# Attention quads weighed one step later, the halo rows normalised beside the last pairs, and the residual added by TensorE, in a fused attention and routed feed-forward kernel

## The chip, the cores and the metric

The kernel runs as one program on all 8 cores of one Trainium2 chip. Each core computes half of one batch row, and no core waits for another. The time is device microseconds (us) of the slowest core. A core has TensorE for matrix products, VectorE, ScalarE, GpSimd and SyncE, and each runs its own instructions strictly in the order of the program; they wait for each other by semaphores. In the rows TensorE is PE (its weight loads are PEld), VectorE is DVE, ScalarE is ACT, GpSimd is POOL and SyncE is SP.

## The reference

Four rows of 512 tokens with 128 channels pass through causal attention with 16 heads of 8 channels, and then through a feed-forward layer in which each token takes one of nine paths:

```python
q, k, v = (x @ W + b for W, b in ((Wq, bq), (Wk, bk), (Wv, bv)))   # 16 heads of 8
attn = softmax(where(causal, q @ k.T / sqrt(8), -inf)) @ v
x = layernorm(x + attn @ Wo + bo)

mixed = mix[0] * x[t - 1] + mix[1] * x[t] + mix[2] * x[t + 1]      # neighbours in time
h = einsum('bsd,pdm->bspm', mixed, W1) + b1                        # 9 paths of 32
paths = einsum('bspm,pmd->bspd', h, W2) + b2
path = argmax(tanh(mixed @ Wo1 + bo1) @ Wo2 + bo2)
x = layernorm(layernorm(x + paths[path]) * gamma + beta)
```

## The kernel before

A core owns 256 queries (two segments of 128) and holds all 512 keys. The mixing of neighbours needs the attention output of two more tokens, one on each side; these two are the halo. Their attention is computed apart, in small products of all heads at once (`halo_scores`, `halo_turn`, `halo_weigh`, and `hout` and `hind` on VectorE).

The heads go in 8 pairs and 4 quads (a quad is two pairs). Queries and keys are split into three bf16 parts each, so that bf16 products keep the accuracy of f32. The rows of the first four pairs come from selecting products on TensorE (`select`), those of the last four through DRAM (`write_k`, `write_q`, `read_k`, `read_q`).

The order is written out by hand as ten steps. In step `s` TensorE computes for pair `s` the scores with queries on the partitions (`max_second`, L674 and L676, into the two banks `second`; `max_first`, L688 and L689, into the bank `first_b`). VectorE takes the row maxima of them (L449, L453), GpSimd splits these in three bf16 parts (L290 to L293), TensorE turns them into rows in the bank `spare` (`shift_rows`, L702) and VectorE adds them to the queries' rows (L463). In step `s` TensorE also computes for pair `s - 2` the scores with keys on the partitions, now with the maximum subtracted (`wide_fill`, L717 and L720, and `narrow_fill`, L730 to L732). ScalarE takes their exponentials into `probs` (L373, L378). The causal mask is always a product of the identity with a mask, added to the block on the diagonal.

A quad is weighed (`weigh`, L741, f32, four heads side by side) in steps 4, 6 and 8: the wide part between the narrow fills of the two heads, the narrow part behind them. All these go to the bank `out_b`. ScalarE takes the result (`take_out`, L384), TensorE turns it (`turn_out`, L764) into the bank `spare`, which it shares with the shift rows, so it also waits until VectorE has added those; VectorE divides by the row sums (`normalise_heads`, L469 and L471). The last quad is weighed behind the steps, one pair after the other, into `second` (`weigh_last`).

Behind the pairs everything is one chain: turn the last quad, normalise, turn `attn` (L843) and put the halo's two columns beside it (L845), copy to `attnT` (ScalarE, L397), multiply by Wo (L850, and L851 for the halo), add the residual (L525), statistics (L514, L517), variance (L519), its power -1/2 on GpSimd (L315), normalise (L530), turn (L857) and go into the feed-forward part. `keep_clock` (L774) issues products with no use between the links of this chain.

## Time and profile before

| | |
|---|---|
| time, median of 3 runs | 79.58 us (79.26 to 79.70) |
| the profiled execution's own time | 78.81 us |
| its span, slowest core (core 7) | 77.1 us |
| spans of cores 0 to 6 | 75.8, 75.8, 75.9, 75.7, 75.8, 75.9, 76.2 us |
| TensorE busy, core 7 | 62.3 us (81%) |
| VectorE busy | 42.6 us (55%) |
| ScalarE busy | 24.8 us (32%) |
| GpSimd busy | 21.8 us (28%) |
| chain that ended last | PE 55%, DVE 23%, issue 9%, POOL 6% of the span |

The span runs from the first to the last instruction of a core; 1.7 us of the execution's time lie around it. The 40 slices of the page cut the span in equal parts. TensorE is nearly full from about 8 to 56 us, VectorE has gaps from about 25 us on, and behind 58 us the engines take turns. TensorE's granted clock is at the lower of its two levels in two slices of core 7 between 42 and 47 us (and in the last two of the span).

### The profile page before, as it was taken

To read this page: it belongs to the slowest core of one execution; us is meant where nothing else is said; L and a number is where in the kernel's file an instruction comes from. 1 tells how busy PE (TensorE), PEld (TensorE's weight loads), DVE (VectorE), ACT (ScalarE), POOL (GpSimd) and SP (SyncE) were. 2 spreads that over 40 slices of the span, in tenths; PEclk is the share of its full clock that TensorE was granted. 3 is DMA by queue.
4 is the path that set the end of the run, shared out by engine and by line. 5 is a ranking of instruction groups with operands and counts; after the bars stand their busy time and mean duration, and the time that the engine had idled before them with its cause. 6 is when DMAs were issued, how large, how long until landed. Compare 5 with 4: busy or idle time off the path is not lost.

```text
span 77.1 us, 1683 instructions; the slowest of 8 cores (75.7 to 77.1 us)
## 1 busy us (share of the span) xinstructions
PE 62.3 (81%) x474; PEld 31.3 (41%) x474; DVE 42.6 (55%) x121; ACT 24.8 (32%) x42; POOL 21.8 (28%) x70
## 2 busy tenths in 40 slices
PE   0997797998989999989997999999898868970000
PEld 0356323444554455444544334654543616470000
DVE  2999922899793986466647202022084361459640
ACT  0606445045390634472348417501200004400000
POOL 3985246051623132122222546000004300001230
PEclk9999999999999999999999559999999999999955
DMA  0762554323521520000000000000000000000002
GB/s 0 231 71 43 166 179 128 57 79 92 125 51 26 139 60 13 0 0 0 0 0 0 0 9 0 0 0 0 0 0 0 0 0 9 0 4 0 0 0 68
DMA packets 4540, 2.99 MB, mean 39 GB/s; under 512 B 1385, under 2 KB 4180, under 8 KB 4532
## 3 DMA queue, kind: packets, MB, share of 16 engines
q1 hardware_dynamic: 3140, 2.33, 12.1%
q10 hardware_dynamic: 1392, 0.56, 2.7%
q8 instruction: 4, 0.07, 0.3%
q14 instruction: 4, 0.03, 0.2%
HBM read 1.97 MB, written 0.92 MB: 37 GB/s over the span
## 4 chain that ended last, share of the span: by engine, by line
PE 55%; DVE 23%; issue 9%; POOL 6%; ACT 1%; DVEq 1%; ACTq 1%; POOLq 0%
PE out_b L741 7%; DVE select_w L428 5%; PE first_b L774 4%; PE second L741 4%; PE second L674 4%; PE first_b L688 3%; DVE nmax L449 3%; POOL rstd L315 3%; PE narrow L730 3%; PE wide L717 3%; PE narrow L732 3%; PE first_b L689 3%; PE second L676 2%; PE spare L764 2%; PE wide L720 2%
## 5 line engine op out<-in xcount | busy, mean ns | idle before, releaser
L449 DVE TENSOR_REDUCE nmax<-second 128x2 f32<-128x1024 f32 x8 | 9.8, 1225 | 7.1 <-PE second L676 5.8
L373 ACT ACTIVATE probs<-wide 128x1024 f32<-128x1024 f32 x8 | 8.2, 1026 | 9.9 <-PE wide L720 9.9
L315 POOL TENSOR_TENSOR rstd<-varp,minus_half 128x2 f32<-128x2 f32 (+1 forms) x3 | 2.3, 762 | 22.3 <-DVE varp L519 22.3
L774 PE MATMUL first_b<-ks,identb 128*128 128x512 bf16 x33 | 8.1, 380 | 0.0
L290 POOL TENSOR_SCALAR nparts<-nmax 128x4 bf16<-128x4 f32 x8 | 2.1, 260 | 18.3 <-DVE nmax L453 18.3
L378 ACT ACTIVATE probs<-narrow 128x512 f32<-128x512 f32 x8 | 4.8, 597 | 5.3 <-PE narrow L732 5.1
L741 PE MATMUL out_b<-probs,v 128*32 128x256 f32 (+1 forms) x96 | 6.0, 373 | 0.0
L463 DVE TENSOR_TENSOR q_rows<-spare,q_rows 128x256 bf16<-128x256 f32 x8 | 3.4, 421 | 4.0 <-PE spare L702 4.0
L453 DVE TENSOR_REDUCE nmax<-first_b 128x2 f32<-128x512 f32 x8 | 5.5, 686 | 0.0
L588 PE MATMUL spare<-junk 128*128 128x512 bf16 x8 | 3.5, 596 | 1.9 <-DVE junk L418 1.9
L688 PE MATMUL first_b<-k_rows,q_rows 64*128 64x256 bf16 x16 | 4.5, 278 | 0.3
L469 DVE RECIPROCAL rden<-spare 128x8 f32<-128x8 f32 x4 | 0.8, 204 | 6.7 <-PE spare L764 6.7
L774 PEld LDWEIGHTS first_b<-ks,identb 128*128 128x128 bf16 x33 | 2.9, 98 | 3.1 <-issue 0.4
L428 DVE COPY select_w<-identb 128x48 bf16<-128x48 bf16 (+2 forms) x24 | 3.8, 435 | 0.2 <-DVE identb L421 0.2
L730 PE MATMUL narrow<-q_rows,k_rows 64*128 64x128 bf16 x16 | 3.6, 226 | 0.3
L732 PE MATMUL narrow<-mask_kq,identb 128*128 128x128 bf16 x16 | 3.7, 233 | 0.0
L689 PE MATMUL first_b<-mask_qk,identb 128*128 128x128 bf16 x16 | 3.7, 229 | 0.0
L674 PE MATMUL second<-k_rows,q_rows 64*128 64x512 bf16 x16 | 3.1, 385 | 0.5 <-POOL nparts L280 0.5
L731 PE MATMUL narrow<-q_rows,k_rows 64*128 64x128 bf16 x16 | 3.5, 221 | 0.0
L717 PE MATMUL wide<-q_rows,k_rows 64*128 64x256 bf16 x32 | 3.3, 286 | 0.0
L400 ACT ACTIVATE gate<-second,bg 32x256 f32<-32x256 f32 x1 | 0.5, 465 | 8.5 <-PE second L868 8.5
L741 PEld LDWEIGHTS out_b<-probs,v 128*32 128x32 f32 x96 | 2.5, 117 | 1.3 <-issue 0.5
(170 smaller groups left out, 115.6 us busy)
## 6 DMA issues: line engine op xcount, KB each, us to landing
k_scratch<-ks SPq DMA_DIRECT2D x3, 128.0 KB, 1.8
k_rows<-k_scratch SPq DMA_DIRECT2D x12, 32.0 KB
xT_wk<-in_xw SPq DMA_DIRECT2D x1, 320.0 KB, 3.1
w<-in_w SPq DMA_DIRECT2D x2, 144.0 KB
q_scratch<-qs ACTq DMA_DIRECT2D x1, 192.0 KB, 2.2
q_rows<-q_scratch SPq DMA_DIRECT2D x2, 96.0 KB
q_scratch<-qs ACTq DMA_DIRECT2D x1, 128.0 KB, 2.3
xb<-in_x_own SPq DMA_DIRECT2D x1, 128.0 KB
```

The lines of the kernel that those rows point to most:

```text
L373: act.activation(probs[:, h:h + 2, 0:512], wide[:, :, :], ACT.Exp, scale=scale).then_inc(s_wide, 1)
L428: dve.tensor_copy(cols, own).then_inc(s_select, 1)
L449: dve.tensor_reduce(nmax[:, pair % 2, 1, :], second[:, :, :], AX.X, ALU.max, negate=True).then_inc(s_smax, 1)
L453: dve.tensor_reduce(nmax[:, pair % 2, 0, :], first_b[:, 0, :].rearrange("r (s c) -> r s c", s=2), AX.X, ALU.max, negate=True).then_inc(s_f ...
L674: pe.matmul(second[:, s, :], q_rows[r, pair, seg(1)], k_rows[r, pair, :], start=True, stop=False)
L688: pe.matmul(first_b[:, 0, at:at + 2 * SEG], q_rows[r, pair, seg(0)], k_rows[r, pair, 0:2 * SEG], start=True, stop=False)
L689: mm = pe.matmul(first_b[:, 0, at + SEG:at + 2 * SEG], identb[:, :], mask_qk[:, :], start=False, stop=True)
L717: pe.matmul(wide[:, s, slot * OWNQ:(slot + 1) * OWNQ], k_rows[r, pair, keys(slot)], q_rows[r, pair, :], start=True, stop=slot == BEFORE)
L730: pe.matmul(narrow[:, 0, at + SEG:at + 2 * SEG], k_rows[r, pair, keys(AFTER)], q_rows[r, pair, seg(1)], start=True, stop=True)
L732: mm = pe.matmul(narrow[:, 0, at:at + SEG], identb[:, :], mask_kq[:, :], start=False, stop=True)
L741: mm = pe.matmul(dst[32 * i:32 * i + 32, cols], v[:, slot, h, :], probs[:, h % 8, at:at + cols.stop - cols.start], start=slot == BEFORE, s ...
L774: pe.matmul(dst, identb[:, :], ks[:, 0, :], start=True, stop=True)
```

## The change

The steps of the pairs stay. What changes:

- Quads: the wide part of quad 0 and 1 is weighed at the end of steps 5 and 7 and the narrow part early in steps 6 and 8; quad 2 in steps 8 and 9; the first half of quad 3 inside step 9. Each quad has a bank of its own or one that is free by then, is turned into its own bank, and the turning no longer waits for the shift rows.
- Halo: `halo_scores` moves from ahead of pair 0 to step 0. The halo's column of attention (a 2-column product), its product with Wo and its whole normalisation move out of the last chain, to steps 8 and 9 on TensorE and to a place ahead of `normalise_heads(2)` on VectorE.
- Residual: `x + bo` is multiplied by the identity into the banks of the Wo product ahead of it, and the additions on VectorE go. Statistics and normalisation read the bank.
- `max_first` has one mask product over both heads instead of two.
- Start: ScalarE zeroes `v` instead of GpSimd; all three `write_q` go from ScalarE's queue to SyncE's; `q_rest` comes ahead of the second part of `k`; some waits change places.
- `keep_clock`: 3 go and 14 become 12.
- The causal mask of the weights stays in mask products for all pairs: there is a new function `cut`, but with `CUT_PAIRS = 0` it issues nothing.

The diff, cut:

```diff
-        halo_bank, turn_bank, shift_bank = out_b[:, 0], spare[:, 0], spare[:, 0]
-        last_out, attnT_bank = second[:, 0], narrow[:, 0]
+        halo_bank, shift_bank, attnT_bank = out_b[:, 0], spare[:, 0], narrow[:, 0]
+
+        out_banks = [out_b[:, 0], out_b[:, 0], first_b[:, 0], second[:, 0]]
-        wo_banks, y_banks = [spare[:, 0], out_b[:, 0], second[:, 1]], [spare[:, 0], first_b[:, 0]]
+        wo_banks, y_banks = [wide[:, 0], wide[:, 1]], [spare[:, 0], first_b[:, 0]]
+        side_bank = second[:, 1]
...
+            sp.wait_ge(s_qf, 1)
+            write_q(sp, 0)
...
-            signal(pool.memset(v[:, :, :, :].rearrange("r n h c -> r (n h c)"), 0.0), s_pool0)
...
+            act.activation(v[:, :, :, :].rearrange("r n h c -> r n (h c)"), junk[:, :].unsqueeze(1).broadcast_to([128, SLOTS, H * 32]),
+                           ACT.Copy).then_inc(s_act0, 1)
...
             for step in range(2, STEPS):
-                if step in (5, 7, 9):
-                    take_out((step - 5) // 2)
+                if step in (6, 8):
+                    take_out((step - 6) // 2)
+                if step == 9:
+                    act.wait_ge(s_ha_mm, 1)
+                    act.activation(halo_cols(attnT), side_bank[:, 0:2], ACT.Copy).then_inc(s_ha, 1)
+                    take_out(2)
...
-            for n in range(LN_COLS):
...
                dve.tensor_tensor(res[r, n, :], wo_banks[n][r, 0:D], own_x, ALU.add).then_inc(s_res, 1)
-            moments(res, LN_COLS, 0, lambda n: (s_res, n + 1))
+            for n in range(NSEG):
+                dve.wait_ge(s_wo_mm, n + 1)
+                stat(0, n, wo_banks[n][:, 0:D])
...
             def max_second(pair):
                 if pair == 0:
-                    pe.wait_ge(s_k0sel, 1)
-                    pe.wait_ge(s_qsel, 1)
                     pe.wait_ge(s_kf, 2)
                     pe.wait_ge(s_rest, 2)
                     pe.wait_ge(s_pool0, SETUP_MASKS)
+                    pe.wait_ge(s_k0sel, 1)
+                    pe.wait_ge(s_qsel, 1)
...
-                mm = pe.matmul(first_b[:, 0, at + SEG:at + 2 * SEG], identb[:, :], mask_qk[:, :], start=False, stop=True)
+                if s:
+                    both = first_b[:, 0, :].rearrange("r (s c) -> r s c", s=2)[:, :, SEG:]
+                    mm = pe.matmul(both, identb[:, :], mask_qk[:, :].unsqueeze(1).broadcast_to([128, 2, SEG]), start=False, stop=True,
...
             def turn_out(quad):
                 pe.wait_ge(s_o, quad + 1)
-                pe.wait_ge(s_shift, min(PAIRS, 2 * quad + 5))
-                if quad:
-                    pe.wait_ge(s_norm, quad)
...
             for step in range(STEPS):
+                if step in (6, 8):
+                    weigh_narrow((step - 6) // 2)
+                if step == 9:
+                    weigh_narrow(2)
+                    pe.wait_ge(s_smax, PAIRS)
+                    pe.wait_ge(s_wide, LAST_PAIR)
+                    weigh_last(2 * LAST_PAIR - 2, (BEFORE, FIRST))
...
-                if step in (4, 6, 8):
-                    weigh_wide((step - 4) // 2)
...
+                if step == 0:
+                    halo_scores()
...
+                    weigh_wide((step - 5) // 2)
+                if step in (6, 8):
+                    turn_out((step - 6) // 2)
+                if step == 8:
+                    pe.wait_ge(s_smax, PAIRS)
+                    pe.wait_ge(s_hind, 1)
+                    pe.matmul(side_bank[:, 0:2], hout[:, :, :].rearrange("r h d -> r (h d)"), hind[:, :], start=True, stop=True).then_inc(s_ha_mm, 1)
+                    weigh_wide(2)
...
-            weigh_last(2 * LAST_PAIR - 2, range(SLOTS))
+            weigh_last(2 * LAST_PAIR - 2, (SECOND, AFTER))
             turn_out(2)
+            pe.wait_ge(s_late, 16 * LATE_LOADS)
+            pe.wait_ge(s_ha, 1)
+            pe.matmul(side_bank[0:2, 128:128 + D], halo_cols(attnT), wo[:, :], start=True, stop=True).then_inc(s_hwo_mm, 1)
...
-            keep_clock(3)
+            pe.wait_ge(s_xb, 1)
+            for n in range(NSEG):
+                pe.matmul(wo_banks[n][:, 0:D], ident[:, :], xb[:, n, :], start=True, stop=False)
             turn_out(3)
             keep_clock(5)
```

TensorE's order at the start, before, from the second parts of pair 0's rows (`ks` and `qs` are the parts of k and q, `out_b` here holds the halo's scores, `narrow` and `spare` pair 1's rows, `wide` in the first rows pair 0's) to the products of pair 0:

```order
L608 MATMUL wide<-ks,select_w 128x512
L636 MATMUL out_b<-kf,q_halo 32x512
L637 MATMUL out_b<-rows_b,halo_b 32x512
L613 MATMUL wide<-qs,select_w 128x256
L608 MATMUL wide<-ks,select_w 128x512
L602 MATMUL narrow<-rows_b,identb 128x512
L608 MATMUL narrow<-ks,select_w 128x512 x3
L613 MATMUL wide<-qs,select_w 128x256
L605 MATMUL spare<-rows_b,identb 128x256
L613 MATMUL spare<-qs,select_w 128x256 x3
L674 MATMUL second<-k_rows,q_rows 128x512 x2
```

The same place now:

```order
L651 MATMUL wide<-ks,select_w 128x512
L656 MATMUL wide<-qs,select_w 128x256
L651 MATMUL wide<-ks,select_w 128x512
L656 MATMUL wide<-qs,select_w 128x256
L645 MATMUL narrow<-rows_b,identb 128x512
L651 MATMUL narrow<-ks,select_w 128x512 x3
L648 MATMUL spare<-rows_b,identb 128x256
L656 MATMUL spare<-qs,select_w 128x256 x3
L717 MATMUL second<-k_rows,q_rows 128x512 x2
L719 MATMUL second<-mask_qk,identb 128x128 x2
L731 MATMUL first_b<-k_rows,q_rows 128x256 x2
L735 MATMUL first_b<-mask_qk,identb 128x2x128
```

The halo's two products left; the last part of pair 0's queries stands ahead of pair 1's products. The halo's products follow behind `first_b`'s mask product, ahead of the selection of pair 2.

TensorE's order around quad 0, before, from the end of step 4's wide fill (`out_b<-probs,v` is the weighing):

```order
L720 MATMUL wide<-mask_kq,identb 128x128 x2
L688 MATMUL first_b<-k_rows,q_rows 128x256
L689 MATMUL first_b<-mask_qk,identb 128x128
L730 MATMUL narrow<-q_rows,k_rows 128x128
L731 MATMUL narrow<-q_rows,k_rows 128x128
L732 MATMUL narrow<-mask_kq,identb 128x128
L741 MATMUL out_b<-probs,v 32x256 x8
L702 MATMUL spare<-identb,nparts 128x128 x2
```

And now, from the last shift rows of step 5 into step 6:

```order
L747 MATMUL spare<-identb,nparts 128x128 x2
L775 MATMUL narrow<-q_rows,k_rows 128x128
L776 MATMUL narrow<-q_rows,k_rows 128x128
L779 MATMUL narrow<-mask_kq,identb 128x128
L788 MATMUL out_b<-probs,v 32x256 x8
L717 MATMUL second<-k_rows,q_rows 128x512 x2
L719 MATMUL second<-mask_qk,identb 128x128 x2
L731 MATMUL first_b<-k_rows,q_rows 128x256
L788 MATMUL out_b<-probs,v 32x128 x8
L762 MATMUL wide<-q_rows,k_rows 128x256 x4
```

The wide weighing no longer stands ahead of the shift rows of its step, and it comes one step later; the narrow one stands ahead of step 6's wide fill.

VectorE's order behind the last shift, before:

```order
L463 TENSOR_TENSOR q_rows<-spare,q_rows 128x256
L469 RECIPROCAL rden<-spare 128x8
L471 TENSOR_TENSOR attn<-spare,rden 128x2x32
L469 RECIPROCAL rden<-spare 128x8
L471 TENSOR_TENSOR attn<-spare,rden 128x2x32
L525 TENSOR_TENSOR res<-spare,xb 128x128
L525 TENSOR_TENSOR res<-out_b,xb 128x128
L525 TENSOR_TENSOR res<-second,xb_halo 2x128
L514 BN_STATS stats<-res 128x6 x2
L514 BN_STATS stats<-res 2x6
L517 BN_AGGR mv<-stats 128x2 x2
L517 BN_AGGR mv<-stats 2x2
```

And now:

```order
L497 TENSOR_TENSOR attn<-out_b,rden 128x2x32
L532 TENSOR_TENSOR res_halo<-second,xb_halo 2x128
L533 BN_STATS stats<-res_halo 2x6
L534 BN_AGGR mv<-stats 2x2
L535 TENSOR_SCALAR varp<-mv 2x1
L537 TENSOR_SCALAR x1<-res_halo,mv,rstd 2x128
L495 RECIPROCAL rden<-first_b 128x8
L497 TENSOR_TENSOR attn<-first_b,rden 128x2x32
L495 RECIPROCAL rden<-second 128x8
L497 TENSOR_TENSOR attn<-second,rden 128x2x32
L542 BN_STATS stats<-wide 128x6 x2
L546 BN_AGGR mv<-stats 128x2 x2
```

The halo's five instructions, with GpSimd's power between the fourth and the fifth, stand ahead of the last two quads; the three additions are gone.

## Rows read from the trace of the kernel before

**Rows 1.** Windows, core 7: stretch, length, busy per engine (count), PEclk, DMA share, GB/s.

```profile
42.62:51.82 9.20, 9.05 (x93) 4.28 (x94) 1.29 (x5) 3.52 (x5) 3.28 (x17) 0.81 0.01 2
```

**Rows 2.** Windows, core 0, the same work as rows 1.

```profile
42.62:50.44 7.82, 7.67 (x93) 4.08 (x94) 1.29 (x5) 3.52 (x5) 3.30 (x17) 1.00 0.01 2
```

**Rows 3.** Timeline, core 7, start: start, length, engine, line, operation, [idle before, releaser].

```profile
9.44 1.05 PE L636 MATMUL out_b<-kf,q_halo 128*32 128x512 f32 x2
...
10.04 0.64 POOL L272 TENSOR_TENSOR qs<-q_rest,qs 128x258 bf16<-128x258 f32 x1 [1.78 <-ACT qs L341]
...
10.41 0.39 PE L637 MATMUL out_b<-rows_b,halo_b 64*32 64x512 bf16 x1
...
11.07 0.38 PE L602 MATMUL narrow<-rows_b,identb 128*128 128x512 bf16 x1
...
12.30 0.38 ACT L352 ACTIVATE q_rows<-wide 128x256 bf16<-128x256 f32 x1 [1.17 <-PE wide L613]
...
13.15 0.39 PE L674 MATMUL second<-k_rows,q_rows 64*128 64x512 bf16 x2 [0.50 <-POOL nparts L280]
```

**Rows 4.** Line L428, core 7: duration ns min/median/max.

```profile
L428 DVE COPY select_w<-identb x24: 119/196/1712, 3.5 to 7.1; 128x48 bf16<-128x48 bf16 x8, 128x32 bf16<-128x32 bf16 x8, 128x16 bf16<-128x16 bf16 x8
```

**Rows 5.** Timeline, core 1, the first part of k.

```profile
6.98 0.69 ACT L332 ACTIVATE ks<-second,wq_b 128x512 bf16<-128x512 f32 x1 [2.97 <-PE second L593]
```

**Rows 6.** Chain that ended last, core 7, steps 1 and 2: start, length, what.

```profile
17.51 0.23 issue
...
19.70 0.32 PE second L674 x2
```

**Rows 7.** Costliest groups: line, op, count | busy, mean ns | idle before.

```profile
L449 DVE TENSOR_REDUCE nmax<-second 128x2 f32<-128x1024 f32 x8 | 9.8, 1225 | 7.1 <-PE second L676 5.8
...
L463 DVE TENSOR_TENSOR q_rows<-spare,q_rows 128x256 bf16<-128x256 f32 x8 | 3.4, 421 | 4.0 <-PE spare L702 4.0
L453 DVE TENSOR_REDUCE nmax<-first_b 128x2 f32<-128x512 f32 x8 | 5.5, 686 | 0.0
```

**Rows 8.** Chain, core 7, steps 3 and 4.

```profile
23.85 0.32 PE second L674 x2
...
24.61 0.16 PE first_b L689
...
26.65 0.39 PE second L674 x2
```

**Rows 9.** Timeline, core 7, the first quad turned.

```profile
34.21 0.41 PE L764 MATMUL spare<-ident,o_sb 128*128 128x128 f32 x2 [0.32 <-DVE q_rows L463]
```

**Rows 10.** Chain, core 7, from the last weighing to the turned x1.

```profile
51.81 0.75 PE first_b L774 x3
52.67 0.41 PE spare L764 x2
...
54.38 0.31 PE narrow L845 x2
...
55.42 0.47 PE spare L850 x2
55.98 0.18 DVE res L525
...
57.76 0.18 DVE varp L519
...
59.05 0.86 DVE x L530 x3
...
60.05 0.41 PE second L857 x2
```

**Rows 11.** Timeline, core 7, second normalisation.

```profile
69.86 0.48 DVE L514 BATCH_NORM_STATS2 stats<-ffn 128x6 f32<-128x128 f32 x2
...
70.73 0.17 DVE L519 TENSOR_SCALAR varp<-mv 128x2 f32<-128x2 f32 x1
71.05 0.72 POOL L315 TENSOR_TENSOR rstd<-varp,minus_half 128x2 f32<-128x2 f32 x1 [10.28 <-DVE varp L519]
```

More of the change, by code:

```diff
@@ L293, in split_max, with cut @@
                 signal(pool.tensor_tensor(part[2], nmax_rest[:, :, :], part[1], ALU.subtract), s_parts)
-            for pair in range(PAIRS):
-                split_max(pair)
-                if pair == 0:
+            def cut(pair, at, taken, ready):
+                h = 2 * pair % 8
+                block = probs[:, h:h + 2, at:at + SEG]
+                pool.wait_ge(taken, pair + 1)
+                signal(pool.affine_select(out=block, in_=block, compare_op=ALU.is_ge, fill=0.0, base=0,
+                                          pattern=[[0, 2], [1, SEG]], channel_multiplier=-1), ready)
+            for step in range(PAIRS):
+                if 0 <= step - 2 < CUT_PAIRS:
+                    cut(step - 2, FIRST * OWNQ, s_wide, s_wide_cut)
+                split_max(step)
+                if step == 0:
                     pool.wait_ge(s_hmax, 1)
                     signal(pool.tensor_scalar(hbias[:, :], hmax[:, :], float(DK) ** -0.5, 1.0, ALU.mult, ALU.mult), s_hbias)
+                if 0 <= step - 2 < CUT_PAIRS:
+                    cut(step - 2, 2 * OWNQ, s_narrow, s_narrow_cut)
             signal(pool.memset(hid[GW:GW + NP, G3 - 1, :], 1.0), s_pool0)
             signal(pool.memset(gate[DM:DM + 1, :], 1.0), s_pool0)
-            signal(pool.memset(mv[:, :, :], 0.0), s_pool0)
             signal(pool.memset(minus_half[:, :], -0.5), s_pool0)
@@ L506, in _ @@
             dve.wait_ge(s_late, 16 * LATE_LOADS)
-            def moments(src, n_cols, norm, ready):
-                before = (0, LN_COLS, LN_COLS + NSEG)[norm]
-                rows = [slice(0, 128 if n < NSEG else 2) for n in range(n_cols)]
-                for n, r in enumerate(rows):
-                    dve.wait_ge(*ready(n))
-                    dve.bn_stats(stats[r, n, :], src[r, n, :]).then_inc(s_stats, 1)
-                for n, r in enumerate(rows):
-                    dve.wait_ge(s_stats, before + n + 1)
-                    dve.bn_aggr(mv[r, n, :], stats[r, n, :]).then_inc(s_mv, 1)
-                dve.wait_ge(s_mv, before + n_cols)
-                dve.tensor_scalar(varp[:, 0:n_cols], mv[:, 0:n_cols, 1], EPS, 1.0, ALU.add, ALU.mult).then_inc(s_var, 1)
@@ L527, in _ @@
+            for n in range(NSEG):
+                aggregate(0, n)
+            variance(0)
             dve.wait_ge(s_rstd, 1)
-            for n in range(LN_COLS):
-                r = slice(0, 128 if n < NSEG else 2)
-                dve.tensor_scalar(x1[r, n, :], res[r, n, :], mv[r, n, 0:1], rstd[r, n:n + 1], ALU.subtract, ALU.mult).then_inc(s_x1, 1)
+            for n in range(NSEG):
+                dve.tensor_scalar(x1[:, n, :], wo_banks[n][:, 0:D], mv[:, n, 0:1], rstd[:, n:n + 1], ALU.subtract, ALU.mult).then_inc(s_x1, 1)
@@ L716, in wide_fill @@
                         r = head_rows(s)
-                        pe.matmul(wide[:, s, slot * OWNQ:(slot + 1) * OWNQ], k_rows[r, pair, keys(slot)], q_rows[r, pair, :],
-                                  start=True, stop=slot == BEFORE)
-                for s in range(2):
+                        mm = pe.matmul(wide[:, s, slot * OWNQ:(slot + 1) * OWNQ], k_rows[r, pair, keys(slot)], q_rows[r, pair, :],
+                                       start=True, stop=slot == BEFORE or pair < CUT_PAIRS)
+                for s in range(2 if pair >= CUT_PAIRS else 0):
                     mm = pe.matmul(wide[:, s, FIRST * OWNQ:FIRST * OWNQ + SEG], identb[:, :], mask_kq[:, :], start=False, stop=True)
```

184 lines of the change are left out of this document (108 added, 76 removed).

## The prediction

> **What bounds the kernel now.** I read the cores first: seven of them take 75.7 to 76.2 us, core 7 takes 77.1 (the table ahead). The windows say why: core 7 did the work from step 8 to the end of the weighing in 9.20 us at a granted clock of 0.81, where core 0 did the same 93 products in 7.82 us at 1.00 [rows 1, 2]. So 1.38 us of the slowest core are the price of a stretch on the lower of the two clock levels (1.2 instead of 2.4 GHz), and the rest is common to all cores.
>
> Then the chain of waits. From 13.15 to 51.81 us it is almost all TensorE, issuing product after product. A step without a quad takes 26.65 - 23.85 = 2.80 us [rows 8], while VectorE needs 1.23 + 0.69 + 0.42 = 2.34 us for a pair [rows 7] and idles for TensorE (5.8 us ahead of L449, 4.0 ahead of L463) [rows 7]. So in the middle a microsecond counts if TensorE issues it or waits in it, not if it only changes place. Behind 51.81 it is a chain of single links: 8.24 us from there to the turned x1 at 60.05 [rows 10], of which VectorE's and GpSimd's links from 55.98 to 59.91 are the largest part.
>
> **Start.** Before, pair 0 began at 13.15 after 0.50 of idle time, though its last operand was written at 12.30 + 0.38 = 12.68 [rows 3]. The row names GpSimd's memset, but nothing in the code waits for it; three more waits stand behind the one on `q_rows`, and they are now ahead of it. The halo's scores (9.44 to 10.41 and some 0.2 for the short product, in all 1.2 us [rows 3]) leave the place where TensorE has to wait anyway. `q_rest` now comes ahead of a copy of 0.4, so ScalarE's second and GpSimd's third part (10.04 to 10.68 [rows 3]) end some 0.25 earlier, at 10.45. From there pair 0's last part and all of pair 1's take what they took from 11.07 to 12.65, 1.6 [rows 3]; pair 0 then begins at about 12.1. But the 1.2 us of the halo come back in step 0, where TensorE is the bound, so step 1 starts only 0.1 earlier, near 15.9. Two things remain. Steps 0 to 2 each save a mask product, and the shift rows of pair 0, for which TensorE waited 0.23 at 17.51 [rows 6], are ready, since VectorE reduced pair 0 a microsecond earlier. I put step 2 at 19.2 instead of 19.70 [rows 6], and step 3 at 23.2 instead of 23.85 [rows 8]: **-0.65**.
>
> SyncE's queue now holds the three `write_q` ahead of the reads of the late rows. TensorE's only idle time ahead of L674 was the 0.50 of pair 0, so the late rows lay ready before pair 4 came, over ten microseconds later: 0, and up to 1 if they had just been in time. ScalarE's zeroing of `v` has 2048 columns; 512 take 0.69 [rows 5], so it is between 0.7 and 2.8, and I take 1.9 since part of 0.69 is fixed. It starts behind the table load at about 4 and ends near 5.9, ahead of core 1's first part of k at 6.98 [rows 5]: 0. On cores with an earlier k it may cost 0.1, or 0.8 at the upper end.
>
> One gain of the start I leave out of the sum. One of the 24 copies of `select_w` took 1712 ns against a median of 196 [rows 4], while GpSimd's memset of `v` ran. Without it VectorE is through up to 1712 - 196 = 1.5 us earlier. On core 1, whose k comes at 6.98 + 0.69 = 7.67 [rows 5], VectorE had nothing to do earlier: gain 0. On core 7 up to 0.8. The slowest core decides, so I take 0. The Trainium skill (GPSIMD Engine Reference, Key points) says that GpSimd shares its SBUF interfaces with VectorE and contends with its 2-port instructions; the trace agrees, with that 1712 ns. By the rule alone the whole 1.5 would be gained on every core, and the sum would be 75; the later k of rows 5 speaks against it.
>
> **Middle, steps 3 to 9.** A mask product of `max_first` takes 0.16 on the chain [rows 8]. The one over both heads has 256 columns; between nothing more than one such product (saves 0.16 a pair, and perhaps 0.1 more because the row-tiled products run on undisturbed) and two of them (saves 0). I take 0.15: 5 pairs in steps 3 to 7, **-0.75** (the first three pairs are in the start's term). Turning a quad waited for VectorE's shift in steps 5 and 7, 0.32 us at 34.21 [rows 9] and as much again in step 7: **-0.6**, since the turn now reads its own bank and stands a step later, where `o_sb` is long written. Weighing the quads a step later moves 1.57 us of products each, and changes their sum not at all: 0. What is behind it in TensorE's queue: the shift rows are no longer delayed by the wide weighing, so VectorE gets them up to 1 us earlier. What becomes late next is VectorE in steps 4 and 5: without weighing, two steps of 2.65 follow one another, and the halo's five small instructions (some 1.1 us) lie there: I count +0.15 of waiting for the maxima. Into the steps come the halo's column product and its Wo product, about 0.25 + 0.3 (the two-column pair took 0.31 [rows 10]): **+0.55**; and two more changes between row-tiled and full products, +0.05. Start and middle together: -0.65 - 0.75 - 0.6 + 0.15 + 0.55 + 0.05 = **-1.25**.
>
> **Last chain.** Three filler products, 0.86 from the end of the weighing to the turn [rows 10], become two f32 products with the identity. One f32 product took 0.47 where it stood alone [rows 10], and less where the next follows at once, so two take 0.6 to 0.95; ScalarE's copy of the last quad was done by 0.5. The turn starts at 0.65, as I take it: **-0.2**, and nothing at the upper end. The halo's 0.31 at 54.38 is gone from the chain [rows 10]: **-0.3**. From the first Wo product done to the variance the chain ran 55.98 to 57.76 = 1.78 for three columns with the additions. In the second normalisation, two columns and no addition, statistics to variance take 70.73 - 69.86 = 0.87 [rows 11]; the second column's product comes 0.05 later than that pattern wants: 0.9, **-0.85**. The power on two columns takes 0.72 [rows 11], and 57.76 to 59.05 shrinks by 0.15: **-0.15**. x1 has two instructions instead of three, of 0.86 / 3: **-0.25**. Reading the bank instead of SBUF in four instructions: no row shows statistics from a bank; L449's reductions from a bank show no more than their column count would; between -0.05 and +0.25 for the four, I take 0. The fillers shrink by 2 of 0.25 [rows 10], 0.5, the chain beside them by 1.25: they end about when x1 does, and 0 to 0.3 too late if they outlast it; I take 0.
>
> The halo's normalisation is queued on VectorE ahead of the last two quads. Its Wo product is done at about 47.8 (of 75.8), then five instructions with links and a power of 0.7 on GpSimd: until 50.0. Quad 3 is turned at about 50.2, but quad 2 has to be normalised first: 0.5. So quad 3 is normalised some 0.35 late, of which five fillers (1.08) hide 0.25: **+0.1**. GpSimd has nothing else to do by then. Further back only the order of three waits ahead of the output's scaling changes, **-0.15**. Together: -0.2 - 0.3 - 0.85 - 0.15 - 0.25 + 0.1 - 0.15 = **-1.8**.
>
> **Sum.** -1.25 - 1.8 = -3.05 us against the profiled execution: 77.1 - 3.05 = 74.05 of span, with the 1.7 around it 75.75. That execution (78.81) was 1.0% below the median of 79.58, so I scale: 79.58 x 75.75 / 78.81 = 76.5, and take **76.4** (for the start's extra on some cores).
>
> **Rivals.**
> A. The clock stays up. The stretch at 0.81 cost core 7 1.38 us [rows 1, 2]; it followed a step in which TensorE had waited twice. With fewer waits no core may show it. For it: seven of eight cores had none there. Against: the median is above the profiled run, so such stretches seem usual. 76.4 - 1.4 = **75.0**.
> B. The middle gives nothing. If the broadcast mask product costs what two did, and VectorE, whose 2.34 a pair is close to 2.65, sets steps 3 to 5, the 0.75 and half of the waits go: +1.2, **77.6**. For it: VectorE's in-order queue with the halo's small work in step 3. Against: its 5.8 us of idle time ahead of L449.
> C. Slower. TensorE's clock falls in the last pairs and stays low to x1. There are 3 fillers fewer ahead of the turn and 2 behind Wo, and the first weighing of quad 3 stands between waits. Work of TensorE on the chain from step 9 on is about 5 us up to the end of the weighing and 2.7 behind it; at the lower level each takes as long again (the 1.38 was such a price). 76.4 + 7 = **83.4** if all of it is low; it turns the sign once more than about 3.6 us of chain work are low beyond what was low before. Against: core 7 came back after some 4 us in the middle of such work.
> D. A queue rival with little weight: VectorE held by the halo ahead of quad 3. The halo's Wo product waits for the last late load and its addition for GpSimd's bias, which is behind the same list as before. If that came 1 us late, 77.4.
> The Trainium skill (TensorE: Matmul & The Clock Gate, HAM oscillation) says that idle gaps between bursts of products lead to a throttled array; by it the thinner last chain speaks for C, and the fuller middle for A. The trace shows only the one drop [rows 1], behind a step with waits.
>
> **How the numbers follow.** Forecast 0.58, A 0.17, B 0.15, D 0.03, C 0.04, and 0.03 for something that eats the gain entirely (within 0.5% of 79.58, about what a measurement of this kernel can tell from no change). Faster by over 0.5%: 0.93; same: 0.03; slower: 0.04. The forecast's own range is 75.6 to 77.3; with A and B, **74.7 to 77.9**.
>
> **What would show it.** Pair 0's products at about 12.1 and step 1 still near 15.9; step 3 at 23.2; a plain step of 2.65; no wait of L810 (the turn) for VectorE; the end of the weighing at about 49.1 on an undisturbed core (50.44 before) and the turned x1 some 6.6 behind it (8.24). The forecast is wrong if a step without a quad still takes 2.8, if VectorE's halo work ends behind quad 3's turn by over 0.5, or if the granted clock is at the lower level anywhere between 47 and 57 us.

## The result and the profile after

The changed kernel takes 0.951 of the time before (95% interval 0.942 to 0.960). Against 79.58 us that is 75.7 us (75.0 to 76.4), a little under the forecast of 76.4 and inside the range. The profiled execution took 75.56 us; the forecast for it was 75.75 (78.81 before). In four of the six executions of this kernel on record (80.2 to 81.1 us; two of the four compared) one core ran at a mean clock of 0.87 and took 78.5 to 79.4 us where the others took 71.7 to 74.2; the ratio leaves such executions out, the plain median of the four, 77.97, does not.

The cores first, span and mean granted clock:

```profile
core 1: 71.9 us, clock 0.960
core 3: 73.5 us, clock 0.939
core 4: 72.1 us, clock 0.974
core 7: 73.8 us, clock 0.945
```

Before, a core whose clock stayed up through the attention took 75.7 to 76.2 us (median 75.8); now 71.9 to 73.2 (median 72.3), so 3.5 us less (3.05 forecast). The slowest core lost only 3.3, from 77.1 to 73.8. It has a stretch at the lower clock level, as core 7 had before [rows 1], but at 31 to 35 us instead of 42 to 47. Windows of core 7, columns as in [rows 1]:

```profile
26.00:28.00 2.00, 1.99 (x17) 0.93 (x17) 1.65 (x8) 1.12 (x2) 0.83 (x4) 1.00 0.28 81
28.00:30.00 2.00, 1.70 (x14) 0.81 (x15) 2.00 (x4) 1.09 (x2) 0.21 (x2) 1.00 0.12 33
30.00:32.00 2.00, 1.99 (x20) 0.96 (x21) 1.93 (x3) 1.02 (x1) 0.66 (x4) 0.90 0.01 4
32.00:34.00 2.00, 2.00 (x18) 0.58 (x18) 0.06 (x1) 0.60 (x1) 0.78 (x4) 0.50 0.04 8
```

From 28 to 30 us TensorE works only 1.70 of 2.00 us, while VectorE is full (2.00). Then the granted clock falls to 0.50, that is to 1.2 GHz. Core 1 had the same gap (1.74) and kept its clock.

The chain of an undisturbed core (core 1), which answers to [rows 6, 8, 10], its main rows:

```profile
11.89 0.32 PE second L717 x2
15.98 0.32 PE second L717 x2
23.03 0.32 PE second L717 x2
27.09 1.24 DVE nmax L475
28.46 0.39 PE second L717 x2
38.43 1.44 PE out_b L788 x32
41.59 0.31 PE second L884 x2
41.90 1.44 PE first_b L788 x32
46.25 0.37 PE first_b L810 x2
50.39 0.42 PE narrow L905 x2
51.43 0.47 PE wide L910 x2
53.22 0.72 POOL rstd L340
54.04 0.74 DVE x L560 x2
55.02 0.41 PE second L917 x2
```

L717 opens a step (the products that `max_second` reduces), L788 weighs a quad, L884 is the halo's column, L905 turns attn, L910 is Wo's product, L917 turns x1. Two rows say that VectorE has come onto the chain: the maxima at 27.09, and step 5 behind them at 28.46. The weighing ends at 48.04.

In the timeline of the same core stands what VectorE did around them, what TensorE waited for in step 5, and what VectorE did behind the weighing:

```profile
25.93 0.27 DVE L521 TENSOR_TENSOR hout<-out_b,haloc 32x128 f32<-32x128 f32 x1
26.91 0.22 DVE L526 TENSOR_SCALAR hind<-haloc,hrec 32x2 f32<-32x2 f32 x1
27.09 1.23 DVE L475 TENSOR_REDUCE nmax<-second 128x2 f32<-128x1024 f32 x1
...
28.46 0.39 PE L717 MATMUL second<-k_rows,q_rows 64*128 64x512 bf16 x2 [0.20 <-DVE nmax L475]
28.82 0.41 DVE L489 TENSOR_TENSOR q_rows<-spare,q_rows 128x256 bf16<-128x256 f32 x1
29.05 0.27 PE L731 MATMUL first_b<-k_rows,q_rows 64*128 64x256 bf16 x1
29.38 0.40 PE L762 MATMUL wide<-q_rows,k_rows 64*128 64x256 bf16 x4
...
49.02 0.33 DVE L537 TENSOR_SCALAR x<-res_halo,mv,rstd 2x128 f32<-2x128 f32 x1 [0.80 <-POOL rstd L337]
49.28 0.19 DVE L495 RECIPROCAL rden<-first_b 128x8 f32<-128x8 f32 x1
49.58 0.23 DVE L497 TENSOR_TENSOR attn<-first_b,rden 128x64 f32<-128x64 f32 x1
49.72 0.20 DVE L495 RECIPROCAL rden<-second 128x8 f32<-128x8 f32 x1
50.02 0.23 DVE L497 TENSOR_TENSOR attn<-second,rden 128x64 f32<-128x64 f32 x1
```

The halo's small work holds the maxima of pair 4 until 27.09 and the last two quads until 49.28, though quad 2 had been turned since about 46.7. The late maxima delay two things in step 5. Its first products wait for the bank `second` (0.20 of idle time ahead of 28.46). Then the wide fill of pair 3 waits for the shifted query rows, which VectorE writes behind the maxima (L489, until 29.23): it starts at 29.38, 0.33 behind L731, where a step earlier the two started 0.02 apart.

### The profile page after: what moved, and what is told of

Its sections match the earlier page's. It is cut to its first block, busy times and chain, and to the rows that moved or that the text cites. A ratio compares the mean times of both kernels' runs of the same rounds, so it can differ in the third digit from the quotient of the medians.

```text
span 73.8 us, 1667 instructions; the slowest of 8 cores (71.9 to 73.8 us)
## 1 busy us (share of the span) xinstructions
PE 60.8 (82%) x465; PEld 31.0 (42%) x465; DVE 41.6 (56%) x120; ACT 26.5 (36%) x44; POOL 20.3 (28%) x69
## 4 chain that ended last, share of the span: by engine, by line
PE 54%; DVE 19%; issue 10%; POOL 6%; DMA 5%; DVEq 1%; ACT 1%; SPq 0%; POOLq 0%; ACTq 0%
DMA rowsf<-in_rows 5%; PE out_b L788 5%; PE first_b L731 4%; PE second L717 3%; PE narrow L775 3%; DVE nmax L475 3%; POOL rstd L340 3%; PE narrow L779 3%; PE wide L762 2%; PE wide L651 2%; PE second L719 2%; PE second L788 2%; PE first_b L788 2%; PE wide L765 2%; PE first_b L735 2%
## 5 line engine op out<-in xcount | busy, mean ns | idle before, releaser
L820 PE MATMUL spare<-ks,identb 128*128 128x512 bf16 x28 | 6.9, 380 | 0.0
L340 POOL TENSOR_TENSOR rstd<-varp,minus_half 128x2 f32<-128x2 f32 x3 | 2.1, 703 | 16.5 <-DVE varp L550 16.5
L731 PE MATMUL first_b<-k_rows,q_rows 64*128 64x256 bf16 x16 | 4.6, 285 | 0.3
L489 DVE TENSOR_TENSOR q_rows<-spare,q_rows 128x256 bf16<-128x256 f32 x8 | 3.4, 419 | 2.3 <-PE spare L747 2.3
L788 PE MATMUL out_b<-probs,v 128*32 128x256 f32 (+1 forms) x64 | 4.1, 394 | 0.0
L820 PEld LDWEIGHTS spare<-ks,identb 128*128 128x128 bf16 x28 | 2.7, 98 | 2.3
L717 PE MATMUL second<-k_rows,q_rows 64*128 64x512 bf16 x16 | 3.3, 412 | 0.2 <-DVE nmax L475 0.2
L788 PE MATMUL second<-probs,v 128*32 128x256 f32 (+1 forms) x32 | 3.2, 329 | 0.0
L651 PE MATMUL wide<-ks,select_w 128*128 128x512 bf16 x9 | 2.8, 379 | 0.3 <-DVE ks L466 0.3
L377 ACT ACTIVATE k_rows<-wide 128x512 bf16<-128x512 f32 x2 | 1.2, 597 | 4.6 <-PE wide L651 4.6
```

Of the source, the lines that this page charges most:

```text
L340: signal(pool.tensor_tensor(rstd[:, 0:NSEG], varp[:, 0:NSEG], minus_half[:, 0:NSEG], ALU.pow), s_rstd)
L717: pe.matmul(second[:, s, :], q_rows[r, pair, seg(1)], k_rows[r, pair, :], start=True, stop=False)
L731: mm = pe.matmul(first_b[:, 0, at:at + 2 * SEG], q_rows[r, pair, seg(0)], k_rows[r, pair, 0:2 * SEG], start=not s, stop=False, skip_group_ ...
L788: mm = pe.matmul(dst[32 * i:32 * i + 32, cols], v[:, slot, h, :], probs[:, h % 8, at:at + cols.stop - cols.start], start=slot == BEFORE, s ...
L820: pe.matmul(dst, identb[:, :], ks[:, 0, :], start=True, stop=True)
```

## The experiments

All are edits of the changed kernel. I compare cores that kept their clock, by the time from the start of pair 0 to the turning of x1, since the start itself differs by core (11.8 to 13.1). In the changed kernel that is 43.20 us (before: 45.51, from 13.17 to 58.68 on core 0). Starts of steps are read from the timeline; it puts a plain step of the kernel before at 2.87 us, where the chain of [rows 8] has 2.80.

**Two mask products again.**

```diff
-                if s:
-                    mm = pe.matmul(both, identb[:, :], mask_qk[:, :].unsqueeze(1).broadcast_to([128, 2, SEG]), ...)
+                mm = pe.matmul(first_b[:, 0, at + SEG:at + 2 * SEG], identb[:, :], mask_qk[:, :], start=False, stop=True)
```

> The changed kernel with max_first as before: each head has its own 128-column mask product. Theory M (the merged mask product is worth what the chain of the changed kernel shows: before 0.21 + 0.16 + 0.21 + 0.16 for the two heads, now 0.21 + 0.21 + 0.21, so 0.11 a pair): 8 pairs x 0.11 = 0.9 later in all, a median core of about 73.1 instead of 72.25, a step without a quad 0.11 longer. Rival V (VectorE sets the steps 3 to 5 and hides TensorE's work there): 0.3 or less in all. Rival P (my prediction's 0.15 a pair and more): 1.2.

Measured: 44.10, so 0.9 more (75.74 us, ratio to before 0.955). The shares are not as thought: step 3 takes 2.87 instead of 2.65, so a merged product saves 0.22, more than the 0.16 of a product alone [rows 8]. The timeline shows where the rest comes from. In the changed kernel (core 1) the scores of the first head and the wide fill start together:

```profile
23.50 0.28 PE L731 MATMUL first_b<-k_rows,q_rows 64*128 64x256 bf16 x1
23.51 0.49 PE L762 MATMUL wide<-q_rows,k_rows 64*128 64x256 bf16 x4
23.93 0.28 PE L765 MATMUL wide<-mask_kq,identb 128*128 128x128 bf16 x2
```

With two mask products (core 0) one stands between them, and they follow one another:

```profile
24.49 0.28 PE L731 MATMUL first_b<-k_rows,q_rows 64*128 64x256 bf16 x1
24.70 0.23 PE L732 MATMUL first_b<-mask_qk,identb 128*128 128x128 bf16 x1
24.87 0.39 PE L758 MATMUL wide<-q_rows,k_rows 64*128 64x256 bf16 x4
25.19 0.28 PE L761 MATMUL wide<-mask_kq,identb 128*128 128x128 bf16 x2
```

From L731 to the wide fill's mask it takes 0.70 instead of 0.43. Steps 4 and 5 together take 6.58 against 6.70, so there the merged product gives nothing: with two products TensorE reaches them later and the waits behind VectorE are gone. Steps 0 to 2 bear 0.48 of the 0.9, the rest of the program 0.42. The time is hardly longer than that of the changed kernel (75.7), although the chain is 0.9 longer; what the clock has to do with it stands below, with "both".

**The addition of the residual on VectorE again, for the two own segments.**

```diff
-                stat(0, n, wo_banks[n][:, 0:D])
+                dve.tensor_tensor(res[:, n, :], wo_banks[n][:, 0:D], xb[:, n, :], ALU.add).then_inc(s_res, 1)
+            for n in range(NSEG):
+                dve.wait_ge(s_res, n + 1)
+                stat(0, n, res[:, n, :])
```

> The changed kernel with the residual added by VectorE again (two additions ahead of the statistics, x1 from SBUF) and three fillers in place of the two identity products. Theory R (the additions were links of the chain): two additions cost about 0.45, x1 from SBUF gives 0.14 back, the fillers ahead of the turn cost 0.15: 0.4 to 0.5 later, median core 72.7. Rival H (most of the 1.0 us that the statistics' part became shorter is the halo's third column, not the additions): 0.2 or less. Rival B (the bank costs as much as the additions): 0.

Measured: from the turning of attn to that of x1 4.89 instead of 4.63 us (core 5), so 0.26. That lies between the two theories. By the timeline the part from the first Wo product to the variance takes 1.30 instead of 0.92, so the additions cost 0.38, and x1 from SBUF gives 0.12 back. Of the 0.86 that this part became shorter against the kernel before, 0.38 are then the additions'. The other 0.48 left with the halo's third column, which no run took by itself.

**The zeroing of `v` on GpSimd again.**

```diff
+            link(pool.memset(v[:, :, :, :].rearrange("r n h c -> r (n h c)"), 0.0))
-            act.activation(v[:, :, :, :].rearrange("r n h c -> r (n h c)"), junk[:, :].unsqueeze(1)..., ACT.Copy)
```

> The changed kernel with v zeroed by GpSimd again, ahead of its masks. Theory S (GpSimd's 2048-column memset holds VectorE's copies): the longest copy of select_w takes 1.7 us again, VectorE is through with them at 7.3 instead of 6.3, rows_b starts at 7.3 instead of 6.9 to 7.2 (where it waits for its load), and pair 0 begins 0.1 to 0.4 later. Rival N (the long copy had another cause): the longest copy stays near 0.3 and nothing moves.

Measured: the longest copy of `select_w` takes 1714 ns again. The memset and the copies in this run (core 5: of a line, the durations are shortest, median and longest in ns):

```profile
3.38 1.80 POOL L268 MEMSET v<- 128x2048 f32 x1
L452 DVE COPY select_w<-identb x24: 120/186/1714, 3.5 to 7.2; 128x48 bf16<-128x48 bf16 x8, 128x32 bf16<-128x32 bf16 x8, 128x16 bf16<-128x16 bf16 x8
```

and in the changed kernel the copies (core 7), and what stands behind them (core 1):

```profile
L454 DVE COPY select_w<-identb x24: 160/186/325, 3.5 to 6.0; 128x48 bf16<-128x48 bf16 x8, 128x32 bf16<-128x32 bf16 x8, 128x16 bf16<-128x16 bf16 x8
...
L456 DVE CAST rows_b<-rowsf 128x770 bf16<-128x770 f32 x1 | 0.6, 565 | 0.6 <-DMA rowsf<-in_rows 0.6
```

It is not one copy but the first four that are held: begun from 3.51 to 3.81, they take 1.48 to 1.71 us each and end between 5.22 and 5.29, just behind the memset at 5.18. The last copy begins at 7.2 instead of 6.0. In the changed kernel VectorE is through earlier and then waits 0.6 us for the load of the rows. Pair 0 began near 12.16 on most cores, where the changed kernel has 11.8 to 13.1, and the time is 75.62 us. So moving the memset frees VectorE, and the load takes the gain, as the prediction assumed when it left it out. The Trainium skill (GPSIMD Engine Reference, Key points) names the shared SBUF interface; the 1714 ns come and go with the memset.

**The halo's scores ahead of pair 0 again.**

```diff
             part_k(1, 0)
+            halo_scores()
             pe.wait_ge(s_qs, 1)
```

> The changed kernel with the halo's scores back ahead of pair 0, where they stood before. In the changed kernel pair 0 began at 11.82 to 13.13 and step 1 4.09 later on every core. The prediction said that moving them only shifts 1.2 us from ahead of pair 0 into step 0 and gains 0.1. Theory P (that is so): pair 0 comes 0.9 to 1.3 later, step 0 takes 2.9 to 3.1, and step 1 begins within 0.15 of where it did (15.9 to 16.2 on cores whose loads land early): total within 0.2 us. Theory W (TensorE waits ahead of pair 0 for the selected rows anyway, so the scores were hidden there before and are dearer now): step 1 begins 0.3 to 0.8 earlier than in the changed kernel.

Measured: step 0 takes 2.69 us instead of 4.09, and on the mean of eight cores step 1 begins 0.85 earlier (15.56 for 16.41), a little more than theory W said. But step 1 then takes 3.79 instead of 3.16, and step 3 begins at 23.24 against 23.46 in the changed kernel, and 23.34 in the changed kernel's second profile. Both theories missed in a step; the total is P's: by step 3 the new place of the halo's scores gains nothing, and may lose 0.1 to 0.2.

**Quads 0 and 1 a step earlier.**

```diff
-                if step in (5, 7):
-                    weigh_wide((step - 5) // 2)
+                if step in (4, 6):
+                    weigh_wide((step - 4) // 2)
```

with narrow part, turn, copy and normalisation a step earlier too.

> The changed kernel with quads 0 and 1 weighed in steps 4 and 6 as before, turned in steps 5 and 7, but in the new banks, so without the wait for the shift rows. Theory T (TensorE's work sets these steps and only the wait of the turn was worth something): within 0.15 of the changed kernel at step 8. Rival O (the later place itself gives time, since the wide weighing no longer stands ahead of the shift rows): 0.5 or more later. Rival E (the earlier place would be better, since it fills TensorE where VectorE is late in steps 4 and 5): 0.1 to 0.3 earlier.

Measured: from pair 0 to the turn of quad 2 35.24 instead of 34.36, 0.88 more; step 6 to 7 took 4.87, longer than any theory had it. The timeline of TensorE showed why:

```profile
35.54 1.07 PE L788 MATMUL out_b<-probs,v 128*32 128x256 f32 x16 [0.64 <-DVE attn L497]
```

Quad 1 shares its bank with quad 0 and waited for the normalisation, which I had queued behind VectorE's maxima. The experiment had two changes in it, so it was repeated with the normalisation ahead of the maxima.

> As quads_early (quads 0 and 1 weighed and turned a step earlier, as in the kernel before, with all else as changed), but with the quad normalised on VectorE ahead of the next pair's maxima, so that the second weighing, which shares its bank, does not wait for it behind them. Theory N (the order of the quads gives nothing by itself, the 0.88 of quads_early was that wait): step 6 to 7 takes 4.2 instead of 4.87, and from pair 0 to the turn of quad 2 34.4 to 34.6, as in the changed kernel (34.36). Theory O (weighing a step earlier puts the wide weighing ahead of the shift rows and so makes VectorE and GpSimd late): 34.8 to 35.2, with step 4 to 5 again at 4.17.

Measured: step 6 to 7 takes 4.17, and pair 0 to the turn of quad 2 34.53 to 34.55, 0.2 more than the changed kernel. So most of the 0.88 was the wait, as theory N had it, and the later place is worth 0.2 as the kernel stands. That is a net figure: with weighing in step 4 TensorE has no wait for VectorE in steps 4 and 5. Against the run with the later place and without that wait (33.80, `hind_later` below) the earlier place costs 0.73. The medians of the two runs (76.04 and 76.23 us) don't tell them apart.

**The turn in the bank of the shift rows again.**

```diff
                 pe.wait_ge(s_o, quad + 1)
+                if quad < 2:
+                    pe.wait_ge(s_shift, 2 * quad + 6)
                 for n in range(NSEG):
-                    mm = pe.transpose(out_banks[quad][:, seg(n)], ...)
+                    mm = pe.transpose(turn_banks[quad][:, seg(n)], ...)
```

The shift rows of pair 6 and the five fillers also wait for the normalisation of the quad before them.

> The changed kernel with quads 0 and 1 turned into the bank of the shift rows again, as before, and so with the turn waiting for VectorE's shift of q_rows. In the changed kernel the turns began at 35.47 and 41.20 without a wait, while VectorE added the shifts at 35.39 to 35.80 and 41.01 to 41.43. Theory T (the prediction's 0.6 for the two waits): the turns come 0.3 to 0.4 later each, the next steps with them, and from pair 0 to the turn of quad 2 0.6 to 0.75 are lost (35.0 to 35.1 instead of 34.36); in time 0.6 to 0.8 us. Theory E (what follows waits for VectorE anyway, and takes the delay in): under 0.3 us.

Measured: 0.90 more to the turn of quad 2 (35.26) and to x1 (44.10): 0.48 at the first turn, 0.40 at the second. The first, on core 2, as [rows 9] had it:

```profile
36.96 0.41 PE L815 MATMUL spare<-ident,o_sb 128*128 128x128 f32 x2 [0.32 <-DVE q_rows L490]
```

So a turn that waits costs 0.4 to 0.5, more than the 0.32 of idle time in the row. The median is 76.39 us. Theory T, and more than it asked.

**The halo's five small instructions a step later.**

```diff
-                if step == 3:
+                if step == 4:
                     dve.wait_ge(s_hout_mm, 1)
```

> The changed kernel with the halo's five small instructions (row sums and indicator) moved on VectorE from step 3 to step 4. In the changed kernel they stood from 25.93 to 27.13, the maxima of pair 4 came at 27.09 behind them, and step 5 began at 28.46, 2.84 behind step 4, where step 4 was 2.65 behind step 3. Theory V (VectorE's own queue, the prediction's 0.15): the maxima of pair 4 begin near 26.6 when their product is done, step 5 begins 2.65 to 2.70 behind step 4, and from pair 0 to the end of the weighing 0.15 to 0.2 are gained. Rival G (GpSimd's parts, which the chain names as what released those maxima): 2.84 again. Rival K: the delay only moves, step 5 to 6 takes 4.0 instead of 3.85, no gain by the end.

Measured: step 4 to 5 takes 2.58 instead of 2.85 and step 5 to 6 3.57 instead of 3.86. In all 0.55 from pair 0 to x1 (42.65); the time is 74.50 us. So it was VectorE's queue, not GpSimd's parts; and theory K, that the delay only moves, is the opposite of what happened. The late maxima of pair 4 had held two things: step 5's first products through the bank `second` (0.26), and then, with the shifted query rows behind them, the wide fill of pair 3 (0.29). Without the delay that fill starts with L731 again (core 1 of this run):

```profile
28.80 0.28 PE L731 MATMUL first_b<-k_rows,q_rows 64*128 64x256 bf16 x1
28.81 0.49 PE L762 MATMUL wide<-q_rows,k_rows 64*128 64x256 bf16 x4
```

**The halo's normalisation between quad 2 and quad 3.**

```diff
+            normalise_heads(2)
             r, h = slice(0, 2), NSEG
...
             dve.tensor_scalar(varp[r, h:h + 1], ...).then_inc(s_hvar, 1)
+            normalise_heads(3)
             dve.wait_ge(s_hrstd, 1)
             dve.tensor_scalar(x1[r, h, :], ...).then_inc(s_hx1, 1)
-            normalise_heads(2)
-            normalise_heads(3)
```

> The changed kernel with the halo's work on VectorE split: quad 2 is normalised first, then the halo's addition, statistics and variance, then quad 3 is normalised, and the halo's x1 comes behind it. In the changed kernel VectorE wrote the halo's x1 until 49.35 while quad 3, turned from 48.68, lay ready near 49.1; its attn came 49.58 (quad 2) and 50.02 (quad 3), and the turning of attn began at 50.39, 1.71 behind the turn of quad 3 (before: 1.49). Theory Q (VectorE's queue holds quad 3): quad 3 is normalised from about 49.15, and the turning of attn begins 1.45 to 1.52 behind quad 3's turn, bounded there by the turn itself (0.41) and five fillers (1.08); x1 0.2 to 0.25 earlier, an undisturbed core near 72.0 instead of 72.2. Theory F (the fillers alone set it, each dearer beside f32 products): 1.71 again, nothing gained.

Measured: turn of quad 3 to the turning of attn 1.33 instead of 1.71, more than theory Q gave (it counted two terms one behind the other that overlap: turn and fillers). 1.33 is also what the kernel before took by its timeline (51.29 to 52.62 on core 0); the 1.49 in the expectation was read from the chain, which has only the later part of that turning. VectorE, core 3 of this run:

```profile
49.53 0.21 DVE L495 RECIPROCAL rden<-second 128x8 f32<-128x8 f32 x1 [0.66 <-PE second L810]
49.84 0.23 DVE L497 TENSOR_TENSOR attn<-second,rden 128x64 f32<-128x64 f32 x1
49.98 0.33 DVE L539 TENSOR_SCALAR x<-res_halo,mv,rstd 2x128 f32<-2x128 f32 x1
```

VectorE now waits for TensorE's turn ahead of quad 3, and the halo's x1 is out of the way. The time is 75.19 us.

**Both, both with a filler less, and the changed kernel beside them.**

> The changed kernel with both earlier edits: the halo's five small instructions on VectorE in step 4 instead of step 3, and its normalisation behind that of quad 2 instead of ahead of it. Singly they gave 0.55 us (step 4 to 6: 6.15 instead of 6.70) and 0.38 us (turn of quad 3 to the turning of attn: 1.33 instead of 1.71). Theory S (they lie at different places of one chain): 0.9 together, pair 0 to the turned x1's first product 42.2 to 42.4 instead of 43.20, an undisturbed core near 71.2 and the time 0.9 us under that of the changed kernel. Rival: the first is given back where the last pairs wait for the exponentials of ScalarE, 0.4 to 0.6 together.

> As both, with four fillers instead of five between the turn of quad 3 and the turning of attn. With the split the fillers were issued until 50.34, the moment at which attn's turning began, and attn was written at 50.07. Theory L (the fillers end last there now): turn of quad 3 to the turning of attn 1.12 to 1.2 instead of 1.33, 0.15 to 0.2 us less. Rival W (the link from VectorE's write to TensorE's start ends as late): within 0.1. Rival C (one product fewer lets the granted clock fall): over 1 us more and a lower level in the granted clock behind the turn.

> The changed kernel itself once more, unchanged, on the same chip as the others of this call, so that their times can be compared with it: 75.2 to 76.2 us, 3.2 to 4.0 under the kernel before.

Measured beside each other: changed kernel 75.57 us (median of 8, 74.16 to 80.50), both 73.39 (73.07 to 73.62, 6 executions), with four fillers 73.54 (73.27 to 74.07). Pair 0 to x1 is 43.20, 42.24 and 42.14. The two edits add up to 0.96, as theory S had it. Four fillers bring the turning of attn 0.13 forward (1.20 for 1.33), 0.10 of it at x1, and the medians show nothing of it. Against the kernel before, "both" stands at 0.935 (0.927 to 0.942), and its slowest execution (73.62) is faster than the fastest of the changed kernel (74.16) and of the kernel before (77.74) beside it.

The time fell by 2.2 us where the chain gave 0.96. The other part fits the clock. The same windows of core 7 in "both":

```profile
28.00:30.00 2.00, 2.00 (x18) 0.91 (x16) 1.68 (x7) 1.41 (x2) 0.84 (x4) 1.00 0.53 19
30.00:32.00 2.00, 1.97 (x24) 0.92 (x24) 1.41 (x3) 0.80 (x2) 0.41 (x2) 1.00 0.24 16
32.00:34.00 2.00, 2.00 (x30) 1.02 (x30) 1.36 (x2) 0.95 (x2) 0.42 (x2) 1.00 0.00 0
```

The gap at 28 to 30 is gone (2.00 busy for 1.70), and the clock stays at 1.00. The slowest core of the profiled run, and core 7:

```profile
core 3: 71.4 us, clock 0.959
core 7: 70.6 us, clock 0.972
```

All executions say the same. In the three kernels with the small work in step 4 (hind_later, both, both_4) none of 128 cores in 16 executions was below a mean clock of 0.95. In the six that have the wait in step 4 (the changed kernel, measured twice, and halo_split, scores_early, dve_residual, v_by_gpsimd, turn_shared) 71 of 280 cores were, in 32 of 35 executions. In their kept profiles, 16 of 56 cores have a stretch at the lower level between 13 and 58 us; all 16 begin between 30.3 and 32.7 us, behind that wait, and cost the core 1.3 to 1.5 us from pair 0 to x1. The 24 cores of the profiles without the wait have none. The two-mask run supports this from another side: the small work still stands in step 3, but TensorE does not wait in steps 4 and 5. None of its 32 cores was under 0.95 (the lowest at 0.950), and no core of its profile has a low stretch behind these steps. One has a stretch elsewhere (core 5, 23.1 to 26.5 us, behind an idle time of 0.21), and quads_early2, which does not wait there either, has one behind waits at 40.0 and 41.2 us. So the wait in step 4 is one such place, not the only one. With eight cores in a program, one of them nearly always pays for it.

## Why the prediction came out, term by term

The sum was right to within 0.5 us per core and 0.2 in the profiled execution. Several terms were not, and the time itself was met with luck: errors of opposite sign cancelled, and by the plain median of the four executions (77.97) it would lie just above the range of 74.7 to 77.9.

- **Start, -0.65.** Pair 0 came at 11.8 to 13.1 (12.1 forecast), step 1 at 15.9 to 17.2, step 3 at 23.46 on the mean of the cores, where before it came at 23.93: -0.47. The mechanism of the scores (no gain) held, and so did the cost of zeroing `v` on ScalarE (1.9 us, as estimated, and hidden) and the gain left out for the load. The reading that one copy was held is wrong, it was four, with the same end.
- **Mask product, 0.15 a pair.** It saves 0.22 where TensorE sets the pace, the 0.1 that the prediction had put as "perhaps" among it, and nothing in steps 4 and 5, where TensorE then waits for VectorE. From step 3 on, 0.42 are left of five times 0.22.
- **Turn waits, -0.6.** Worth 0.90. The second wait was 0.42 in the trace of the kernel before (at 42.20, core 7), not 0.32 again; the rest of the difference is not explained by a run.
- **VectorE late in steps 4 and 5, +0.15.** The step of the prediction that failed most: 0.55 on the chain of every core. It was named, with its place, but sized by waiting for the maxima alone (0.26), and not by the second wait, for the shifted query rows behind them, which follows from the same lateness (0.29). With the mask products, on the same stretch, it makes 5 x 0.22 - 0.55 = 0.55 of gain (0.42 by the run with two masks) for the 0.6 forecast. And it had a price that no term held, the clock.
- **Weighing a step later, 0.** Not so. Where wide and narrow part now follow at once, 32 products take 1.44, where 16 and 16 took 1.00 and 0.57: 0.13 less for each of quads 1 and 2. Quad 0 is weighed in two parts as before and gains nothing. The run with the earlier place gives 0.2 for the later one as a whole, the wait of step 4 set against it.
- **Halo's products, +0.55.** Column 0.31 and Wo some 0.24, as forecast.
- **Last chain, -1.65 to the turned x1.** That is the -1.8 without the part behind x1. Measured -1.27 (from 8.24 to 6.97). The turn began 0.64 behind the weighing (0.65 forecast), the statistics gained 0.86 (0.85), the power 0.16 (0.15). Too large was the gain of x1 (0.25 forecast; 0.02 measured, 1.00 to 0.98 from its start to the turning): two instructions from the bank take 0.74, three from SBUF took 0.86 [rows 10]. The halo ahead of quad 3 cost 0.38 (1.33 to 1.71 from the turn to attn's turning; 0.1 forecast), and the run with the split gave back just that. The halo's column gained 0.38 (1.42 to 1.04 from there to Wo; 0.3 forecast).
- **Behind x1, -0.15.** Measured -0.2.

So the middle gave more than forecast, 1.54 us from step 3 to the end of the weighing for 0.6, and the start and the last chain less. The errors had opposite signs, and the sum hid them. Of the signs that the prediction named, the plain step of 2.65 came in step 3 and not in step 4, which took 2.85 on every core.

**The rivals.** A (the clock stays up) did not come. The kernel has fewer waits of TensorE, but the one behind step 4 is new, and the low stretch stands behind it now. In the kernels without that wait the clock did stay up, as A had it. B (the middle gives nothing) had the right culprit, VectorE's queue in step 3, and was wrong that it would eat the middle's gain. C (a fall in the last pairs that stays) is not seen in any profile: between 38 and 58 us core 7's granted clock was at the higher level. But its price is on record: in 9 of the 35 executions of the six kernels with the wait one core ran at a mean clock of 0.87, and they took 80.0 to 81.1 us where the others took 74.2 to 77.3; in none of the 28 executions of the six other edits. No trace of such an execution was kept, so where the clock was low in them is not known. D's mechanism came in the forecast's own place: the halo held quad 3 for 0.38, without a late load.

Open: what decides which core falls to the lower level behind the same wait; what happened in the executions with a core at 0.87; and about 0.4 of the middle's 1.54 us, which no experiment took by itself: -0.55 (masks and VectorE), -0.9 (turn), -0.26 (weighing) and +0.55 (halo) make -1.16.

## What to carry to other kernels

Small instructions in an in-order queue are costed by everything that another engine waits for behind them, not by their own length or by the first wait alone; here 1.1 us of halo work in the wrong step cost 0.55 in two places. Look for the step in which the engine that sets the pace has other work (the weighing) and put them there. And count a new short wait of TensorE in a full stretch also as a risk to the clock, on eight cores of which the slowest gives the time.

## What the runs showed of the hardware

- TensorE stood idle for VectorE for 0.20 and 0.07 us (0.55 on the chain) around step 5. In the kernels with these waits a quarter of the cores (71 of 280) came to a mean clock under 0.95, and core 7 ran from about 31 to 35 us at 1.2 GHz; none of 128 did in the kernels without them. The low stretch costs a core 1.3 to 1.5 us, more than the waits. The Trainium skill (TensorE: Matmul & The Clock Gate, HAM oscillation) speaks of gaps between bursts; the trace agrees in part: on core 7 the granted clock fell to 0.50 behind the waits and stayed at 1.00 without them, but core 1 had the same waits and stayed at 1.00.
- One memset on GpSimd, 2048 columns of f32 in 1.80 us, held four copies of VectorE (16 to 48 columns) for 1.48 to 1.71 us each, until it ended; elsewhere the median of such a copy is 0.19.
- A mask product over both heads (256 columns) saves 0.22 us over two of 128, though one such product takes 0.16 on the chain: two 64-row products that it no longer separates start 0.01 us apart instead of 0.38.
- VectorE's x1 took 0.37 us an instruction from a PSUM bank and 0.29 to 0.30 from SBUF at the same 128 columns.
